# The two-of-eight choice of the last mixture taken in five parts, its exponential made on GpSimd, its table and token addition in the stage before

## The edit

In the attention stage, VectorE adds `gate * base` to the tokens for each sample right after it has made the sample's normalised tokens, and ScalarE loads the table of silu after its last exponential. In the mixture stage, GpSimd fills a tile with e and raises it to the shifted logits, in place of ScalarE's exponential, and begins with the low halves of the weights after the sixth product, not the fourth. VectorE finds the first maximum ahead of product 0 and does the rest in pieces after products 0 to 4; some small operations are fused, and the masked logits get a tile of their own (`l3`).

```diff
@@ attention stage, VectorE, "shn"
                         dve.tensor_scalar(qf[:, b, :], core.base[:, b, :], hrr[:, b:b + 1], None, ALU.mult).then_inc(hn_ready, 1)
+                        dve.scalar_tensor_tensor(out=core.x[:, b, :], in0=core.base[:, b, :], scalar=core.gate[0:S, 3:4],
+                                                 in1=core.x[:, b, :], op0=ALU.mult, op1=ALU.add)
@@ attention stage, ScalarE, "sst"
                         act.activation(spT[:, n % 4, :], bank_of("sst", b, j)[0:S, 0:W], ACT.Exp, scale=HD1 ** -0.5)\
                            .then_inc(sprobs_ready, 1)
+                        if n == B * NC:
+                            act.preload_act_table_set("silu_and_others")
@@ mixture stage, GpSimd
-                pool.wait_ge(p_ready, FC)
+                pool.memset(base[:], math.e).then_inc(base_ready, 1)
+                pool.wait_ge(base_ready, 1)
+                pool.wait_ge(diff_ready, 1)
+                pool.tensor_tensor(combine[:], base[:], l2[:], ALU.pow).then_inc(exp_ready, 1)
+                pool.wait_ge(p_ready, FC + 2)
                 for j in M_PIECES["ex1"]:
                     mixture_low(core, pool, j)
@@ mixture stage, VectorE
-                def best(n):
-
-                    step(dve.tensor_reduce(mx[:], l2[:], AX.X, ALU.max))
-                    step(dve.tensor_tensor(eq[:], l2[:], widen(mx[:], 2, E1), ALU.is_equal))
+                def first_of_best(of):
+
+                    step(dve.tensor_reduce(mx[:], of[:], AX.X, ALU.max))
+                    step(dve.tensor_tensor(eq[:], of[:], widen(mx[:], 2, E1), ALU.is_equal))
                     for b in range(B):
                         last = dve.tensor_tensor_scan(run[:, b, :], ones[:, b, :], eq[:, b, :], 0.0, ALU.mult, ALU.add)
                     step(last)
-                    step(dve.tensor_scalar(run[:], run[:], 1.0, None, ALU.is_equal))
-                    step(dve.tensor_tensor(eq[:], eq[:], run[:], ALU.mult))
-                    step(dve.tensor_tensor(sel[:], sel[:], eq[:], ALU.add))
+
+                def rest_of_best(n):
+                    step(dve.scalar_tensor_tensor(out=eq[:], in0=run[:], scalar=1.0, in1=eq[:], op0=ALU.is_equal, op1=ALU.mult))
                     if n == 0:
 
-                        dve.wait_ge(exp_ready, 1)
-                        step(dve.scalar_tensor_tensor(out=l2[:], in0=eq[:], scalar=-MASKED, in1=l2[:], op0=ALU.mult,
+                        dve.tensor_copy(sel[:], eq[:])
+                        step(dve.scalar_tensor_tensor(out=l3[:], in0=eq[:], scalar=-MASKED, in1=l2[:], op0=ALU.mult,
                                                       op1=ALU.add))
-
-                def shares():
-
+                    else:
+                        step(dve.tensor_tensor(sel[:], sel[:], eq[:], ALU.add))
+
+                def chosen():
+                    dve.wait_ge(exp_ready, 1)
                     step(dve.tensor_tensor(combine[:], combine[:], sel[:], ALU.mult))
                     step(dve.tensor_reduce(tot[:], combine[:], AX.X, ALU.add))
+
+                def shares():
                     step(dve.reciprocal(tot[:], tot[:]))
-                    step(dve.tensor_scalar(tot[:], tot[:], core.gate[0:S, 3:4], None, ALU.mult))
-                    step(dve.tensor_tensor(combine[:], combine[:], widen(tot[:], 2, E1), ALU.mult))
-                    step(dve.scalar_tensor_tensor(out=core.x[:], in0=core.base[:], scalar=core.gate[0:S, 3:4],
-                                                  in1=core.x[:], op0=ALU.mult, op1=ALU.add))
+                    step(dve.scalar_tensor_tensor(out=combine[:], in0=combine[:], scalar=core.gate[0:S, 3:4],
+                                                  in1=widen(tot[:], 2, E1), op0=ALU.mult, op1=ALU.mult))
...
-                step(dve.memset(sel[:], 0.0))
                 step(dve.memset(ones[:], 1.0))
                 dve.wait_ge(diff_ready, 1)
+                first_of_best(l2)
                 for e in range(E1):
                     for i in range(FC * e, FC * (e + 1)):
                         product(i)
                         if i >= 1:
                             low(i - 1)
-                        if e == 0 and i % FC < TOP:
-                            best(i % FC)
-                    if e == 0:
-                        shares()
+                        if i == 0:
+                            rest_of_best(0)
+                        if i == 1:
+                            first_of_best(l3)
+                        if i == 2:
+                            rest_of_best(1)
+                        if i == 3:
+                            chosen()
+                        if i == 4:
+                            shares()
@@ mixture stage, ScalarE
-                act.wait_ge(diff_ready, 1)
-                act.activation(combine[:], l2[:], ACT.Exp).then_inc(exp_ready, 1)
```

More of the change, by code:

```diff
@@ L16 @@
+import math
 from contextlib import ExitStack
@@ L1932, in experts1_stage @@
         combine = st.sb("combine", [S, B, E1])
-        l2, eq, run, sel, ones = (st.sb(n, [S, B, E1]) for n in ("l2", "eq", "run", "sel", "ones"))
+        l2, l3, eq, run, sel, ones, base = (st.sb(n, [S, B, E1]) for n in ("l2", "l3", "eq", "run", "sel", "ones", "base"))
         mx, tot = st.sb("mx", [S, B]), st.sb("tot", [S, B])
@@ L1941, in experts1_stage @@
         (u_written, z_written, g_ready, p_ready, hi_ready, lo_ready, y_written, x_updated, dve_step,
-         exp_ready, diff_ready) = (st.sem(n) for n in
+         exp_ready, diff_ready, base_ready) = (st.sem(n) for n in
             "u_written z_written g_ready p_ready hi_ready lo_ready y_written x_updated dve_step "
-            "exp_ready diff_ready".split())
+            "exp_ready diff_ready base_ready".split())
         with nc.Block() as block:
```

## The computation

```python
logits = xt @ router_w                       # xt: normalised tokens, 112 x 256 a sample
probs = softmax(logits)
topv, topi = top_k(probs, 2)
topv = topv / sum(topv)
combine = sum(topv[..., None] * one_hot(topi, 8))
h1 = einsum('th,ehi->eti', xt, w1)           # 8 experts, 256 -> 512
h3 = einsum('th,ehi->eti', xt, w3)
ye = einsum('eti,eih->eth', silu(h1) * h3, w2)
out = h + einsum('te,eth->th', combine, ye)  # h: the tokens ahead of the mixture
x = x + tanh(g_ffn[1]) * out
```

## Where the time went without the edit

| what | before |
|---|---|
| time, 3 runs | median 390.41 us, 389.53 to 406.32 |
| profiled execution | 392.3 us; span of its slowest core (core 1) 390.5 us, spans of the cores 385.7 to 390.5 |
| busy share of the span | TensorE 86%, VectorE 55%, ScalarE 48%, GpSimd 37% |
| last attention stage: its last operation (`logits` copied) | begins at 320.02 us |
| last mixture: first matmul, first product on VectorE, end of the last outputs | 321.40, 324.02, 387.28 us |
| VectorE from the end of the fourth product's turn to the fifth product (`shares`) | 329.57 to 334.69 us |
| granted TensorE clock, 319.5 to 326.0, 326.0 to 331.3, 331.3 to 337.5, 337.5 to 345.9, 353.1 to 387.3 us | 0.50, 0.99, 0.91, 0.87, 1.00 of full |

### Profiler output for the unedited kernel

How to read it: one execution, slowest core, us unless ns; L and a number is a source line. 1 busy time by engine, 2 the same in 40 slices (tenths; PEclk the granted TensorE clock), 3 DMA queues, 4 the chain that set the end, 5 groups by cost and what they waited for, 6 DMA issues and landing times. The chain is left out here.

```text
span 390.5 us, 7498 instructions; the slowest of 8 cores (385.7 to 390.5 us)
## 1 busy us (share of the span) xinstructions
PE 333.9 (86%) x2827; PEld 273.8 (70%) x2827; DVE 214.6 (55%) x489; ACT 187.2 (48%) x427; POOL 145.9 (37%) x82
## 2 busy tenths in 40 slices
PE   0888986697599999999999378999998849699996
PEld 0444755465499888888888246987876738699996
DVE  3477774625836343354541357774345427878863
ACT  2276753222356656457663174554243416366441
POOL 2100060300387595677882057533200002646600
PEclk9999999555599999999999758999588957899999
DMA  5598600680038999999998035440000004133000
GB/s 141 145 321 274 227 2 0 206 285 1 0 111 160 262 288 286 310 297 315 318 293 292 3 111 163 161 163 2 0 2 0 3 0 164 51 132 142 3 2 24
DMA packets 37035, 55.24 MB, mean 141 GB/s; under 512 B 2666, under 2 KB 27656, under 8 KB 36872
## 3 DMA queue, kind: packets, MB, share of 16 engines
q1 hardware_dynamic: 36472, 54.53, 46.1%
q10 hardware_dynamic: 528, 0.24, 0.3%
HBM read 53.38 MB, written 0.23 MB: 137 GB/s over the span
## 5 line engine op out<-in xcount | busy, mean ns | idle before, releaser
L775 POOL TENSOR_TENSOR w_first<-w_staged,w_first 128x1024 f16<-128x1024 f32 x32 | 71.4, 2252 | 56.9 <-ACT w_first L766 56.9
L1353 POOL TENSOR_TENSOR m_split<-w_staged,m_split 128x1024 f16<-128x1024 f32 x24 | 51.1, 2140 | 46.4 <-ACT m_split L1346 23.3
L1283 PE MATMUL ex_yb<-w_second,ex_h 128*128 128x256 f32 x256 | 59.1, 384 | 0.3 <-DVE ex_yf L1174 0.2
L1283 PEld LDWEIGHTS ex_yb<-w_second,ex_h 128*128 128x128 f32 x256 | 47.4, 190 | 6.4 <-issue 0.5
L1271 PE MATMUL ex_hid<-ex_xT,w_first 128*128 128x128 f16 x768 | 47.6, 224 | 1.2 <-ACT ex_xT L1215 0.8
L1271 PEld LDWEIGHTS ex_hid<-ex_xT,w_first 128*128 128x128 f16 x768 | 45.0, 100 | 4.0 <-issue 3.1
L1228 ACT ACTIVATE ex_h<-ex_hid,b 128x128 f32<-128x128 f32 x128 | 36.1, 374 | 11.5 <-PE ex_hid L1271 11.5
L766 DVE CAST w_first<-w_staged 128x1024 f16<-128x1024 f32 x15 | 16.1, 1080 | 28.3 <-DMA w_staged<-in_w 24.0
L1179 DVE SCALAR_TENSOR_TENSOR ex_y<-ex_yf,ex_slot_gate,ex_y 128x256 f16<-128x256 f32 x16 | 25.4, 1589 | 9.3 <-ACT ex_y L1242 9.3
L2070 PE MATMUL ex_z<-hT,m_split 128*128 128x224 f16 x192 | 25.4, 271 | 3.8 <-DVE ex_p L1996 3.8
L2001 DVE TENSOR_TENSOR ex_split<-ex_p,ex_split 128x224 f16<-128x224 f32 x32 | 26.3, 822 | 0.2 <-ACT ex_split L2043 0.2
(11 more groups left out here) (333 smaller groups left out, 598.6 us busy)
## 6 DMA issues: line engine op xcount, KB each, us to landing
w_staged<-in_w SPq DMA_DIRECT2D x16, 1024.0 KB, 15.8
w_second<-in_w SPq DMA_DIRECT2D x16, 1024.0 KB, 14.5
w_staged<-in_m_w SPq DMA_DIRECT2D x24, 512.0 KB, 6.0
b<-in_b SPq DMA_DIRECT2D x1, 2048.0 KB, 12.4
xa_wl<-in_w0l SPq DMA_DIRECT2D x1, 768.0 KB, 12.6
k<-khi SPq DMA_DIRECT2D x16, 46.9 KB, 7.3
ctx<-in_ctx SPq DMA_DIRECT2D x2, 281.2 KB
rows<-in_rows SPq DMA_DIRECT2D x1, 544.5 KB, 18.2
```

Of the source, the lines that this page charges most:

```text
L775: eng.tensor_tensor(core.w_first[:, e % RING, 1, at], core.w_staged[:, e % STAGES, at], core.w_first[:, e % RING, 0, at], ALU.subtract).th ...
L1283: last = pe.matmul(yb[0:SLOTS, 0:D], h[:, e % 2, f, :], core.w_second[:, e % RING, f * D:(f + 1) * D], start=(f == 0), stop=(f == FC - 1))
L1353: eng.tensor_tensor(core.m_split[e][:, 1, n, :], core.m_staged[:, e % M_STAGED, n, :], core.m_split[e][:, 0, n, :], ALU.subtract).then_inc ...
```

## Timing with the edit

Change in run time: -1.3%.

The changed kernel is faster, by 1.3%: the ratio to the kernel before is 0.9871, 95% interval 0.9834 to 0.9907. Applied to the 390.41 us of before, that is 385.4 us. The plain median of all six executions is 392.2 us (383.98 to 418.91) against 397.75 us for before in its six; in half of the executions of the changed kernel some cores ran TensorE at a lower mean clock (0.81 to 0.87 instead of about 0.90), three of before are as long, and the ratio leaves such executions out.

A forecast was written before the change was run, and what follows sets the result against it. TensorE was taken to bound the kernel where the change acts, except during one stop of 3.83 us. That plus 1.67 us of slow clock, 5.5 us, came off 390.4 us: 384.9 us, range 383.2 to 387.8.

The forecast's parts named there:

- The gap: Mixture stage, between fourth and fifth product: TensorE's standstill while VectorE does all of `shares` should go wholly, 3.83 us.
- The clock behind it: Second z group and first outputs after TensorE's stop: the slow clock should go, 0.55 + 1.12 = 1.67 us.
- The hold by GpSimd: VectorE's `shares` block: much of it waits for GpSimd; the product of `combine` with the selection took 2.03 us.
- What the late release costs: GpSimd's low halves begin about two products later; expert 4 needs them first, more than 20 us off.
- Table load: Silu's table load, moved into attention-stage idle time: already hidden or inside TensorE's stop, so it brings nothing more.
- The addition: Token addition, moved into VectorE's attention-stage idle time: already hidden or inside TensorE's stop, so it brings nothing more.
- The power: GpSimd before the first product: if 16 elements took 8.8 us and held VectorE, time 393.2 us; thought unlikely.
- The spreading: VectorE's choice of experts: no product has more than about 1 us of it behind, less than matmuls leave free.
- The sum of 5.5 us: Mixture stage: total expected saving, 3.83 us of TensorE's standstill plus 1.67 us of slow clock after it.

## Looking back

### Why the prediction was wrong in its number and mostly right in its reasons

**The main cause of the outcome.** The kernel got faster because GpSimd no longer makes the low halves of the weights, 2.1 us each, beside VectorE's choice of the experts. Before, two small operations of that choice, on 16 and on 2 elements a partition, took 2.10 and 1.63 us instead of 0.17 and 0.23, each ending with one of GpSimd's; TensorE stood still for 3.8 to 4.2 us, and the half clock it then got cost up to 1.7 us more. The last mixture, from its first matmul to the end of its last outputs, went from 65.6 to 60.1 us by the whole change. Releasing GpSimd two products later, that one line alone in the kernel before, cut it to 61.8 us, 3.8 of the 5.5. Putting the early release back into the changed kernel brought it to 64.4 us and more.

**The gap.** TensorE's stop between the fourth and the fifth product was forecast to go wholly, 3.83 us, and it did. On the seven cores that the forecast did not read it had been longer, 4.10 to 4.16 us.

**The clock behind it.** The slow matmuls behind the stop were forecast to cost 1.67 us. From the stop to the end of the first outputs TensorE took 6.18 us on six of the eight cores and 5.9 to 6.0 on two, against 4.35 at full clock without a stop: 1.83 us, of which 0.17 is the restart. Of the granted clock the runs show that it fell to its lower level after waits of 4.1, 3.3 and 2.8 us and did not after 1.0 us. By the Trainium skill (page "TensorE: Matmul & The Clock Gate", Part 1, "What's actually happening") the two levels are 1.2 and 2.4 GHz; the trace agrees, with groups of six matmuls at 1.12 and 0.57 us.

**The hold by GpSimd.** The reading that most of the block was waiting, not work, was right. The Trainium skill (page "SBUF — State Buffer", "Who interferes with whom") says that a VectorE instruction with two SBUF inputs contends with a GpSimd instruction that reads SBUF, not with one that only writes it, and that the one behind blocks fully. The traces agree for the low halves (2.10 us beside a subtraction of GpSimd, 0.17 without) and for the fill (0.38 us beside a memset). They differ for the power, below.

**What the late release costs.** The prediction said that the later low halves do no harm, since expert 4 is the first to need them and is far off. This looked only at who needs their result, and put the cost at nothing. Late, they pile up: six run back to back for 13.4 us, each of VectorE's low halves of `p` in that time takes 1.2 to 1.8 us instead of 0.38, VectorE falls behind with the turns of the third expert, and TensorE, already at the fourth, waits 0.5 us and loses 0.7. With two of the six replaced by a fill, the wait and the loss went (59.3 against 60.0 us); with the early release put back, the wait went too. This was the one step of the mechanism that missed. It did not show in the number by luck: on the profiled core the clock rose half a microsecond earlier at the start of the stage. Between cores whose clock rose alike the change brought 5.2 to 5.4 us, not 5.5.

**Table load, power and token addition.** Nothing was expected of moving the table load, and the changed kernel with the exponential and the load back at the start of the stage on ScalarE is as fast on its best core, 59.99 us. The addition was said to lie inside the gap; moved alone it gave 0.8 us of the gap. The power, feared as the way to a slower kernel, took 2.90 us, not 8.8, and held nothing.

**The spreading.** It was expected to leave no product with more of the choice behind it than TensorE could hide, and it did. Without it, with the late release and the addition moved alone, the stage took 61.0 us against the 60.0 of the whole change on cores whose clock rose early in the stage. On cores whose clock rose late it took 61.3, against 61.1 of the changed kernel with the exponential on ScalarE.

**The number.** Forecast: 384.9 us, range 383.2 to 387.8. The sum of 5.5 us fits the stage (65.59 to 60.07 us, 5.5) and the ratio (385.4 us by it, 5.0 less). What failed is the step from the sum to the time: the 5.5 us were taken off the 390.4 us of the first three executions, as if later ones stood on the same base, although one of the three had taken 406.32 us. The kernel before had a median of 397.75 us over six executions, the changed one 392.2, which lies outside the range: three of its six took 383.98 to 385.84 us, inside the range, and in the other three (398.57 to 418.91) some cores ran at a mean clock of 0.81 to 0.87 instead of 0.90. The difference was forecast well, the level was not. Why those cores got the lower clock is open.

### What to carry to other kernels

When a tiny VectorE operation takes microseconds, look at what GpSimd ran at that instant and compare where both end: if they end together, the cure may be one changed wait on GpSimd, before any rewriting of VectorE's chain. Work that is put off for such a reason does not vanish; ask what it will sit on when it comes in one piece, not only who needs its result. And judge a change of one stage by that stage's own stretch over all cores, since the stages ahead let it start anywhere within 5.6 us over the cores and runs.

### What the runs showed of the hardware that was not expected

GpSimd's power of 16 elements a partition took 2.90 us; of one element, 0.55 us. Both its inputs lie in SBUF, yet VectorE's comparison with two SBUF inputs, begun 0.17 us after it, took its usual 0.17 us, and so did a fused one at 321.32 us, still within it by the profile's span of the power, which is rough on GpSimd; all eight cores show the same. Beside GpSimd's subtraction of 1024 elements, a VectorE operation of the same form took 2.10 us. So not every GpSimd operation with SBUF inputs holds VectorE, or not for its whole duration; whether size or kind decides was not tried.

In the operations that were held, the form counted: beside GpSimd's subtraction `TENSOR_REDUCE` and `RECIPROCAL` kept their 0.17 us, and so did the product that reads one input from PSUM, 0.39 us, while those on two SBUF operands and the `TENSOR_SCALAR` waited.
